# Depthwise-separable convolutions, quantized: the first intermediate written in PSUM's partition order, by ScalarE's queue

**Profile.** How to read it: one execution, slowest core, us unless ns; L and a number is a source line. 1 busy time by engine, 2 the same in 40 slices (tenths; PEclk the granted TensorE clock), 3 DMA queues, 4 the chain that set the end, 5 groups by cost and what they waited for, 6 DMA issues and landing times.

```text
span 2755.9 us, 107136 instructions
## 1 busy us (share of the span) xinstructions
PE 1408.9 (51%) x48482; PEld 833.0 (30%) x48482; DVE 1951.3 (71%) x1471; ACT 1410.1 (51%) x995; POOL 101.4 (4%) x175
## 2 busy tenths in 40 slices
PE   0000048777777577777888888883322222222222
PEld 0000035554545422224555555551011100100110
DVE  8999968777677789986888888885444444444444
ACT  0000037655665588876888888883333333323332
POOL 0000011111011100000000000000000000000000
PEclk9999999999999899999999999996555555555655
DMA  9999989999999877775888888898999999999999
GB/s 396 426 426 427 426 298 400 421 382 382 377 381 383 256 279 285 291 280 163 245 248 246 247 249 246 247 292 294 429 429 430 429 429 429 429 429 430 429 429 402
DMA packets 131504, 972.75 MB, mean 353 GB/s; under 512 B 15248, under 2 KB 15504, under 8 KB 64656
## 3 DMA queue, kind: packets, MB, share of 16 engines
q1 hardware_dynamic: 117648, 821.35, 80.1%
q10 hardware_dynamic: 13824, 151.00, 12.9%
HBM read 670.31 MB, written 301.99 MB: 353 GB/s over the span
## 4 chain that ended last, share of the span: by engine, by line
DMA 41%; PE 21%; SPq 12%; ACT 11%; DVE 8%; issue 7%; DVEq 0%; ACTq 0%; POOL 0%
DMA arena<-ints 24%; PE psum L889 13%; DMA arena<-x 11%; ACT arena L730 9%; SPq L270 8%; DMA ints<-arena 4%; DVE arena L699 3%; PE psum L876 3%; SPq L240 3%; DMA out<-arena 2%; DVE col L482 2%; PE psum L934 2%; ACT arena L772 2%; PE psum L929 1%; PE psum L930 1%
## 5 line engine op out<-in xcount | busy, mean ns | idle before, releaser
L900 PE MATMUL psum<-arena,pw_mat 128*128 128x384 f16 x1536 | 405.2, 405 | 650.2 <-DVE arena L615 552.9
L876 PE MATMUL psum<-arena,diag_pair 32*64 32x384 f16 x18432 | 436.4, 346 | 502.2 <-DVE arena L500 361.3
L730 ACT ACTIVATE arena<-psum 128x1536 int16<-128x1536 f32 (+1 forms) x384 | 490.1, 1290 | 342.1 <-DMA ints<-arena 124.5
L832 ACT ACTIVATE arena<-psum,col 128x1536 f32<-128x1536 f32 x192 | 301.4, 1627 | 564.7 <-PE psum L900 466.9
L876 PEld LDWEIGHTS psum<-arena,diag_pair 32*64 32x64 f16 x18432 | 309.0, 112 | 629.5 <-issue 377.1
L889 PE MATMUL psum<-arena,diag 32*32 32x384 f16 x27648 | 367.4, 328 | 92.9 <-ACT arena L730 79.6
L900 PEld LDWEIGHTS psum<-arena,pw_mat 128*128 128x128 f16 x1536 | 145.4, 113 | 876.7 <-issue 709.3
L615 DVE TENSOR_SCALAR arena<-arena,col 128x6144 int16<-128x6144 int16 x48 | 90.2, 1880 | 441.1 <-DMA arena<-ints 441.1
L889 PEld LDWEIGHTS psum<-arena,diag 32*32 32x32 f16 x27648 | 302.5, 88 | 184.6 <-issue 164.3
L482 DVE TENSOR_REDUCE col<-arena 128x1 f32<-128x3072 f32 x96 | 321.7, 3353 | 28.9 <-DMA arena<-x 28.3
L699 DVE TENSOR_TENSOR arena<-arena 128x3072 f32<-128x3072 f32 x96 | 318.0, 3352 | 14.8 <-ACT arena L832 14.8
(11 more groups left out here) (81 smaller groups left out, 704.1 us busy)
## 6 DMA issues: line engine op xcount, KB each, us to landing
arena<-x SPq DMA_DIRECT2D x282, 1536.0 KB, 22.2
arena<-ints SPq DMA_DIRECT2D x144, 1536.0 KB, 10.6
ints<-arena SPq DMA_DIRECT2D x384, 384.0 KB, 6.5
out<-arena ACTq DMA_DIRECT2D x96, 1536.0 KB, 14.2
pww<-pw_w SPq DMA_DIRECT2D x1, 128.0 KB, 2.0
eye_sb<-eyes SPq DMA_DIRECT2D x1, 80.0 KB, 1.9
dwwq<-dw_q SPq DMA_DIRECT2D x1, 36.0 KB, 1.9
dww<-dw_w SPq DMA_DIRECT2D x1, 9.0 KB, 1.7
```

Of the source, the lines that this page charges most:

```text
L730: nc.scalar.activation(dst, psum[:, bank:bank + banks, 0:TE], ACT.Copy, scale=BITS_ONE).then_inc(evacuated, 1)
L832: nc.scalar.activation(dst, src, ACT.Relu, bias=obias, scale=oscale).then_inc(p5_relu, 1)
L876: last = nc.tensor.matmul(dst.rearrange("p (r w) -> p r w", w=W), diag_pair[i * QUAD:(i + 1) * QUAD, 3 * m + kw, :], four_apart(img1_f16, ...
L900: last = nc.tensor.matmul(psum[:, bank + j, 0:TE], pw_mat[:, v, :], src, start=True, stop=True)
```

**Old kernel.**

| | before |
|---|---|
| median of 3 runs | 2759.13 us |
| the profiled execution's own time | 2757.74 us |
| span of its profile | 2755.9 us |
| TensorE busy | 1408.9 us (51%) |
| VectorE busy | 1951.3 us (71%) |
| ScalarE busy | 1410.1 us (51%) |
| moved by DMA | 972.75 MB, 353 GB/s over the span |
| chain that ended last: DMA, and SyncE's queue (SPq) | 41%, 12% |

**Reference program.**

```
def fake_quant(x, bits):
    qmax = float(2 ** (bits - 1) - 1)
    scale = max(max(abs(x)) / qmax, 1e-08)
    return clip(round(x / scale), -qmax - 1.0, qmax) * scale

def qconv(x, w, b, groups, pad):
    return conv(fake_quant(x, 8), fake_quant(w, 4), groups, pad) + b

y = qconv(x, w1, b1, groups=128, pad=1)   # depthwise 3x3
y = qconv(y, p1, pb1, groups=1, pad=0)    # pointwise
y = relu(y)
y = qconv(y, w2, b2, groups=128, pad=1)   # depthwise 3x3
y = qconv(y, p2, pb2, groups=1, pad=0)    # pointwise
return relu(y) + x
```

**Patch.**

`ints1` is laid out as chunk, partition of PSUM, run. A chunk of it is stored by one transfer of 128 partitions, each 12,288 contiguous bytes, begun by ScalarE after the first evacuation of the following chunk, on ScalarE's own queue. The loads of `ints1` in stages 3 and 4 now gather each partition from four pieces of 3,072 bytes, and put the channels in the order (channel in group, group); the weights and biases that the next steps use are permuted on the way in to match (`back`). Stage 4's stores (`ints2`) and stage 5 stay as they were.

```diff
-    ints1 = nc.dram_tensor("ints1", (NB + 1, C, NCH, NT, RUN), I16, kind="Internal").ap()[1:NB + 1]
+    ints1 = nc.dram_tensor("ints1", (NB + 1, NCH, P, NT * RUN), I16, kind="Internal").ap()[1:NB + 1]
...
 (SyncE)
-            def store(i, c, ints, stage, stored, evacs, head_evac):
-                for evac in evacs:
-                    sp.wait_ge(evac, NSTEP * i + (SPC * c + SPC + head_evac))
+            def store2(i, c):
+                sp.wait_ge(p4_evac_act, NSTEP * i + (SPC * c + SPC + HEAD4_EVAC))
+                sp.wait_ge(p4_evac_dve, NSTEP * i + (SPC * c + SPC + HEAD4_EVAC))
                 for j in range(NT):
-                    dst = ints[i, :, c, j, :].rearrange("(g c) n -> c g n", g=NT)
-                    src = stage[c % 3][j * QUAD:(j + 1) * QUAD, :].rearrange("p (g n) -> p g n", g=NT)
-                    sp.dma_start(dst, src).then_inc(stored[c % 3], 16)
+                    dst = ints2[i, :, c, j, :].rearrange("(g c) n -> c g n", g=NT)
+                    src = stage2[c % 3][j * QUAD:(j + 1) * QUAD, :].rearrange("p (g n) -> p g n", g=NT)
+                    sp.dma_start(dst, src).then_inc(p4_stored[c % 3], 16)
...
-                store(i, c, ints1, stage1, p2_stored, [p2_evac], HEAD2_EVAC)
...
-            def load_y(ints, arrived, i, c):
-                sp.dma_start(yring[c % 3], ints[i, :, c].rearrange("c j n -> c (j n)")).then_inc(arrived[c % 3], 16)
+            def load_y1(arrived, i, c):
+                src = ints1[i, c].rearrange("(j c) (g n) -> (c g) j n", j=NT, g=NT)
+                sp.dma_start(yring[c % 3].rearrange("p (j n) -> p j n", j=NT), src).then_inc(arrived[c % 3], 16)
...
 (ScalarE)
+            def store1(i, c):
+                act.wait_ge(p2_evac, NSTEP * i + (SPC * c + SPC + HEAD2_EVAC))
+                act.dma_start(ints1[i, c], stage1[c % 3]).then_inc(p2_stored[c % 3], 16)
+
-            def act_step2(i, k):
+            def act_step2(i, k, first=False):
                 if k % PASS1 == 0:
                     quant2(i, BPP * (k // PASS1) + 2)
-                evac(i, k, 4 * (k % 2), NT, stage1, p2_conv, p2_stored, p2_stats, 1, p2_evac)
+                evac(i, k, 4 * (k % 2), NT, stage1, p2_conv, p2_stored, 16, p2_stats, 1, p2_evac)
+                if k % SPC == 0:
+                    if k:
+                        store1(i, k // SPC - 1)
+                    elif not first:
+                        store1(i - 1, NCH - 1)
...
 (host)
+    back = 32 * (m % 4) + m // 4
...
-        "dw_b": np.stack([np.asarray(L0_conv_b1), np.asarray(L0_conv_b2)], axis=1),
+        "dw_b": np.stack([np.asarray(L0_conv_b1)[back], np.asarray(L0_conv_b2)], axis=1),
```

More of the change, by code:

```diff
@@ L75, in separable_convs @@
         dww = sb("dww", [P, 2, 9], F32)
-        dwwq = sb("dwwq", [P, 2, NT, 9], F32)
+        dwwq = sb("dwwq", [P, 2, NT + 1, 9], F32)
         dwb = sb("dwb", [P, 2], F32)
@@ L82, in separable_convs @@
         dw_int = sb("dw_int", [P, 2, 9], I16)
-        dwq_int = sb("dwq_int", [P, 2, NT, 9], I16)
+        dwq_int = sb("dwq_int", [P, 2, NT + 1, 9], I16)
         pw_int = sb("pw_int", [P, 2, P], I16)
         dw_code = sb("dw_code", [P, 2, 9], F32)
-        dwq_code = sb("dwq_code", [P, 2, NT, 9], F32)
+        dwq_code = sb("dwq_code", [P, 2, NT + 1, 9], F32)
         pw_code = sb("pw_code", [P, 2, P], F16)
@@ L288, in _, with load_y2 @@
                 chunk2(NB - 1, c, last=True)
-            def load_y(ints, arrived, i, c):
-                sp.dma_start(yring[c % 3], ints[i, :, c].rearrange("c j n -> c (j n)")).then_inc(arrived[c % 3], 16)
+            def load_y1(arrived, i, c):
+                src = ints1[i, c].rearrange("(j c) (g n) -> (c g) j n", j=NT, g=NT)
+                sp.dma_start(yring[c % 3].rearrange("p (j n) -> p j n", j=NT), src).then_inc(arrived[c % 3], 16)
+            def load_y2(ints, i, c):
+                sp.dma_start(yring[c % 3], ints[i, :, c].rearrange("c j n -> c (j n)")).then_inc(p5_in[c % 3], 16)
             sp.wait_ge(p2_quant_dve, 2 * NPASS1 * NB)
@@ L295, in _ @@
             for k in range(3):
-                sp.wait_ge(p2_stored[k], 64 * (NC // 3))
+                sp.wait_ge(p2_stored[k], 16 * (NC // 3))
             for c in range(3):
-                load_y(ints1, p3_in, 0, c)
+                load_y1(p3_in, 0, c)
             for c in range(3, NCH):
                 sp.wait_ge(p3_pw, 2 * NWC * (c - 2))
-                load_y(ints1, p3_in, 0, c)
+                load_y1(p3_in, 0, c)
             with sp.Fori(1, NB) as i:
@@ L304, in _ @@
                     sp.wait_ge(p3_pw, 2 * NW * i + 2 * NWC * (c - 2))
-                    load_y(ints1, p3_in, i, c)
+                    load_y1(p3_in, i, c)
             def load4(i, c):
                 sp.wait_ge(p4_quant, 2 * NCH * i + 2 * (c - 2))
-                load_y(ints1, p4_in, i, c)
+                load_y1(p4_in, i, c)
             def load_x5(i, q, images=x_ch):
@@ L318, in chunk4 @@
                     load4(i + 1, c + 3 - NCH)
-                store(i, c, ints2, stage2, p4_stored, [p4_evac_act, p4_evac_dve], HEAD4_EVAC)
+                store2(i, c)
                 if last and c < XS - 1:
@@ L324, in _ @@
                 sp.wait_ge(p3_pw, 2 * NWC * (NC - 2 + c))
-                load_y(ints1, p4_in, 0, c)
+                load_y1(p4_in, 0, c)
             with sp.Fori(0, NB - 1) as i:
@@ L336, in _ @@
             for c in range(3):
-                load_y(ints2, p5_in, 0, c)
+                load_y2(ints2, 0, c)
             for c in range(3, NCH):
                 sp.wait_ge(p5_pw, SPC * (c - 2))
-                load_y(ints2, p5_in, 0, c)
+                load_y2(ints2, 0, c)
                 for q in (2 * c, 2 * c + 1):
@@ L348, in _ @@
                     sp.wait_ge(p5_pw, NSTEP * n + (NSTEP + SPC * (c - 2)))
-                    load_y(ints2[1:NB], p5_in, n, c)
+                    load_y2(ints2[1:NB], n, c)
                     for q in (2 * c, 2 * c + 1):
@@ L455, in _ @@
             last.then_inc(w_diag, 1)
-            nc.vector.tensor_reduce(dw_shift, dw_code[:, CONV1], AX.X, ALU.add)
-            nc.vector.tensor_reduce(dwq_shift, dwq_code[:, CONV1], AX.X, ALU.add)
+            nc.vector.tensor_reduce(dw_shift, dwq_code[:, CONV1, NT], AX.X, ALU.add)
+            nc.vector.tensor_reduce(dwq_shift, dwq_code[:, CONV1, 0:NT], AX.X, ALU.add)
             link(nc.vector.tensor_reduce(pw_shift, pw_code[:], AX.X, ALU.add))
@@ L720, in _, with evac @@
             nc.scalar.activation(pw_neg[:], psum[:, 0, 0:P], ACT.Copy, scale=-1.0).then_inc(pw_mats, 1)
-            def evac(i, k, bank, banks, stage, conv, stored, counted, per_chunk, evacuated):
+            def evac(i, k, bank, banks, stage, conv, stored, per_store, counted, per_chunk, evacuated):
                 c, t = divmod(k, SPC)
@@ L725, in evac @@
                 if t == 0 and not first:
-                    act.wait_ge(stored[c % 3], 64 * (NCH // 3) * i + 64 * (c // 3))
+                    act.wait_ge(stored[c % 3], per_store * (NCH // 3) * i + per_store * (c // 3))
                     act.wait_ge(counted, per_chunk * (NCH * i + (c - 2)))
@@ L746, in quant2 @@
                                      ACT.Identity, bias=offset_col, scale=ainv[:, 0:1]).then_inc(p2_quant_act, 1)
-            def act_step2(i, k):
+            def store1(i, c):
+                act.wait_ge(p2_evac, NSTEP * i + (SPC * c + SPC + HEAD2_EVAC))
+                act.dma_start(ints1[i, c], stage1[c % 3]).then_inc(p2_stored[c % 3], 16)
+            def act_step2(i, k, first=False):
                 if k % PASS1 == 0:
                     quant2(i, BPP * (k // PASS1) + 2)
-                evac(i, k, 4 * (k % 2), NT, stage1, p2_conv, p2_stored, p2_stats, 1, p2_evac)
+                evac(i, k, 4 * (k % 2), NT, stage1, p2_conv, p2_stored, 16, p2_stats, 1, p2_evac)
[4 more added lines that the diff above has]
+                        store1(i - 1, NCH - 1)
             for k in range(NSTEP):
-                act_step2(0, k)
+                act_step2(0, k, first=True)
             with act.Fori(1, NB) as i:
@@ L757, in _ @@
                     act_step2(i, k)
+            store1(NB - 1, NCH - 1)
             act.wait_ge(scale_ready, 1)
@@ L808, in act_step4 @@
                 if k >= LAG4:
-                    evac(i, k - LAG4, 4, ACT_BANKS, stage2, p4_conv, p4_stored, p4_stats, 2, p4_evac_act)
+                    evac(i, k - LAG4, 4, ACT_BANKS, stage2, p4_conv, p4_stored, 64, p4_stats, 2, p4_evac_act)
                 elif not first:
-                    evac(i - 1, k - LAG4 + NSTEP, 4, ACT_BANKS, stage2, p4_conv, p4_stored, p4_stats, 2, p4_evac_act)
+                    evac(i - 1, k - LAG4 + NSTEP, 4, ACT_BANKS, stage2, p4_conv, p4_stored, 64, p4_stats, 2, p4_evac_act)
             for k in range(NSTEP):
@@ L818, in _ @@
             for k in range(NSTEP - LAG4, NSTEP):
-                evac(NB - 1, k, 4, ACT_BANKS, stage2, p4_conv, p4_stored, p4_stats, 2, p4_evac_act)
```

(13 more changed lines are left out.)

**Estimate beforehand.** The prediction took stage 2 to be bound by DMA over most of its length, at 380 GB/s. From 2759 us it took 46 off stage 2 and added 12 for stalls in stages 3 and 4: 2725 us, range 2693 to 2775.

**After the run.** The kernel now needs 0.82% less time.

The kernel takes 2736.65 us in the median (2732.35 to 2743.31), against 2759.13 us before: a ratio of 0.9918 with a 95% interval of 0.9898 to 0.9937, about 22.5 us less. The profiled execution of the changed kernel has a span of 2736.9 us, against 2755.9.

What follows compares the result with a forecast made beforehand.

Steps and rivals of the forecast that it cites:

- the 46 us expected of stage 2: Stage 2: 1.4 us less for each of some 33 chunks (12.4 us at 380 GB/s, 11.0 at 429), 46 us off.
- 12 us set aside for stages 3 and 4: Stages 3 and 4: 12 us added for stalls, most in stage 3, because their loads now gather short pieces.
- The step that failed: Stage 2, 600 to 896 us: bound by DMA, engines always busy but moving only 380 GB/s, against stage 5's 429.
- 7.3 us for the loads: Stage 2: at 429 GB/s the loads of x take 7.3 of a chunk's 12.4 us.
- 5.1 us, 310 GB/s, for the small ones: Stage 2: 5.1 us left per chunk in 3,072-byte pieces, about 310 GB/s; stage 3's 5.5 us per chunk just fits it.
- stores would no longer stand behind loads: Stage 2: stores become 12,288-byte rows on their own queue, so they no longer wait behind loads; no separate size given.
- The rate that did not come: Stage 2: after the change a chunk takes 11.0 us, at stage 5's 429 GB/s.
- The rival, gathered loads at some 240 GB/s: Stages 3 and 4: DMA-bound, +48 and +34 us, kernel near 2795 us; no own chance, slower overall 0.17.
- The claim that ScalarE's 48 issues are cheap: Stage 2: ScalarE's 48 issues of stores are small against its slack; no time given.

**Why the prediction was right on the total and wrong on the reason.**

The forecast was 2725 us in a range of 2693 to 2775, faster; 2736.65 us was measured. That it lies in the range is in part luck: the 46 us expected of stage 2 were 27 too many, and 12 us set aside for stages 3 and 4, which were not needed, took some of that back.

**The main cause.** Before the change, stage 2 was held by staging buffers that came free too late. ScalarE, which moves every step out of PSUM, stood still for 124.5 us in that stage until a store had landed, and TensorE, which waits for it, for 129.9 us. After the change ScalarE's wait for stores is nil, TensorE's for ScalarE 86.0 us, and the stage ends 19.0 us earlier, which is the whole gain of the span. The proof is the kernel before with nothing of the change, but two more staging buffers, and the loops of stage 2 unrolled for them: ScalarE's wait for stores is nil too, though the stores land no sooner (11.7 us in the median against 11.2), and it takes 2738.39 us, against 2751.96 for the same unrolled loops with three buffers. These 13.6 us come from the buffers alone; the intervals of the two ratios to the kernel before, 0.9899 to 0.9955 and 0.9959 to 0.9989, just clear each other. The changed kernel with its loops unrolled too takes 2733.29 us, 18.7 us below that control; the last 5 us between the two remedies (2738.39 and 2733.29) were not separated, and the intervals of the two overlap.

**Why the change frees the buffers, and why it takes both of its halves.** A chunk takes (933.4 - 395.1) / 47 = 11.5 us, so a staging buffer is wanted again about 23 us after it was filled, and about 20 us after the changed kernel begins its store, one step late. The store lands in 11.8 us there: in time. With large rows, but in SyncE's queue behind the loads of x, it landed in 27.7 us, ScalarE waited 115.1 us, and the kernel took 2751.38. On ScalarE's own queue over 128 partitions, but in pieces of 3,072 bytes, it landed in 23.4 us, ScalarE waited 113.5 us, and it took 2750.93. With the four old stores merely moved to ScalarE's queue, it waited 82.2 us for them, lost 30.0 in issuing, and took 2761.68. Of these ways to store, only an own queue and large rows together meet the deadline. Five staging buffers move it instead: a buffer is then wanted again after four chunks, some 46 us, and not after two.

**Why small pieces land late on a queue of their own.** The packets in the trace of the changed kernel show the two queues taking turns: while a store runs, between 600 and 860 us, 2,718 packets of the loads start beside 2,816 of the stores, all of 12,288 bytes. The trace does not name the engine of a packet, but put end to start the packets form about 16 sequences, as many as a core has DMA engines. In these, of the stretches of store packets between two load packets, 1,639 of 1,965 are one packet long, and with the store in pieces of 3,072 bytes still 2,179 of 2,632. At such turns a store in packets of a quarter of the size gets a quarter as much through for each load packet that it waits for. That fits the 23.4 us, but no run changed the turns themselves. The Trainium skill, "DMA: Bandwidth & Descriptors", section "Queues, rings and completion order", says that each DMA engine goes round-robin between the queues that it has work for, by packets; the alternation in the trace agrees, and no run here shows how many descriptors a turn holds.

**The step that failed.** The prediction read "DMA engines busy all the time at 380 GB/s, against 429 in stage 5" as a saturated DMA made slow by small pieces, and took 46 us for stage 2 from the ratio of the two rates. It was 19. The busy share of 1.00 did not mean that no more could pass: with identical stores on the identical queue, two more staging buffers raised the rate between 600 and 860 us from 377 to 392 GB/s, at a share of 1.01, where unrolled loops alone gave 372. Nor are the small pieces dear by themselves: a packet of 3,072 bytes takes 121 ns in the median and one of 12,288 takes 460, so the small one costs 5% more per byte. What the share hides is that packets grow longer. Between 600 and 860 us the packets of the loads took 520 ns in the mean before, 503 with five staging buffers and 480 after the change, and packets of that size 461 in stage 5, always with a median of 460. Over 16 engines a chunk's 256 load packets thus held the DMA for 8.3 us before, and its 512 small ones, at 128 ns in the mean, for 4.1 us, which is 384 GB/s. The prediction had taken 7.3 us for the loads, and by subtraction 5.1 us, 310 GB/s, for the small ones: it charged them with what lengthened the loads' packets. What lengthens a packet, and how more buffers shorten it, was not tested. The wait of ScalarE for stores stood among the prediction's rows and was the cause; it was taken for a symptom. That stores would no longer stand behind loads was foreseen, and is one of the two halves that were needed, but nothing of the 46 us was worked out from it.

**The rate that did not come.** After the change, stage 2 ran at 401 GB/s between 600 and 860 us, not 429. Its chain of waits there (start, us, what) is now load of x, ScalarE's quantization, next load into the freed buffer:

```profile
630.45 33.78 DMA arena<-x
...
664.34 2.96 ACT arena L749
...
667.44 30.37 DMA arena<-x
...
697.92 2.96 ACT arena L749
```

With eight buffers for x instead of six, and stage 2's loops unrolled in both, the rate rose from 400 to 413 GB/s without ending the stage earlier in the profile (924.6 against 925.4 us). The medians were 2723.8 and 2733.29 us, but 5.9 of the 6.7 us between the two profiled spans came up behind stage 2, where both run the same code. So the forecast's other 27 us are not explained by that ring alone, and what holds stage 2 now is open.

**The 12 us allowed for stages 3 and 4.** The forecast set them aside for stalls, since loads are now gathered from pieces of 3,072 bytes there. They were not needed: from the first quantization to the last, stage 3 took 257.4 us before and 258.0 after, stage 4 616.5 and 616.0. A load of 1536 KB lands in 6.4 us in the median in stage 3, against 6.1 before, and in 10.9 in stage 4, against 10.6. The rival, gathered loads at some 240 GB/s and a kernel of 2795 us, fell with it: stage 3 moved 290 GB/s between 960 and 1200 us, against 287. Its rate had been taken from stage 4's stores by subtraction, while nothing in that stage asked for more.

The claim that ScalarE's 48 issues are cheap held: one is 0.34 us in its timeline, while SyncE before stood some 9.4 us over the four of a chunk.

**What to carry to other kernels.**

A DMA busy share of 1.00 does not say that the DMA is the limit: look for who waits for a landing, compare that landing with the time until the buffer is wanted again, and try one more buffer before reshaping the transfers. When a store is moved to a queue of its own, give it rows as large as those of the traffic it shares the engines with, or it may land no earlier than behind them. A rate got by subtraction charges every slowdown of the stage to whatever is left over; the durations of the packets themselves show where it lies.

**What the runs showed of the hardware that was not expected.**

The last load of x in the changed kernel was issued at 880.48 us and landed 33.89 us later, as slowly as in full traffic, though the DMA engines were mostly idle by then. The chain, and then the windows (columns as above; the last two are DMA share and GB/s):

```profile
880.48 33.89 DMA arena<-x
```

```profile
888.00:900.00 12.00, 8.74 (x416) 6.10 (x400) 12.00 (x5) 9.13 (x6) 6.29 (x2) 1.00 0.44 184
900.00:912.00 12.00, 11.22 (x536) 8.05 (x520) 9.10 (x4) 6.01 (x5) 0.90 (x3) 1.00 0.46 193
912.00:924.00 12.00, 5.18 (x176) 3.26 (x184) 7.35 (x4) 6.87 (x4) 0.23 (x3) 0.72 0.06 24
```

From 887.7 us on, the last 32 packets of loads start one after another, never two at once, over 25.8 us. That is one in 0.81 us, where a packet takes 0.46 us alone and 0.92 with one of a store in turn: about what a single DMA engine does. So one engine seems to run behind the others, and a load lands when its slowest engine does. Two more kernels with this store end stage 2 alike: with the loops unrolled the last 28 load packets go one at a time over 17.2 us, with eight buffers for x as well the last 44 over 29.9 us. Before the change it was 17 over 10.6 us. This is read from the traces and was not tested; it could be why more buffers for x did not end the stage earlier, since they would only let the other engines run further ahead.

Unrolling stage 2's loops on SyncE, VectorE and ScalarE alone brought some 6 us in the kernel before (2751.96 us, ratio 0.9974, 0.9959 to 0.9989), which no wait in the profile had announced.
